# A mixture-of-experts result summed in DRAM by accumulating indirect writes instead of gathered per token

**Profiler page.** The page is one execution under the profiler, slowest core; times in us unless marked ns, Lnnn a source line. Parts: engine busy times, 40 slices in busy tenths (PEclk is TensorE's granted clock), DMA queues, the critical chain, the costliest instruction groups (busy, mean ns, idle before and its releaser), DMA issues.

```text
span 1236.9 us, 30942 instructions
## 1 busy us (share of the span) xinstructions
PE 1098.7 (89%) x10800; PEld 918.9 (74%) x10800; DVE 564.5 (46%) x1803; ACT 468.0 (38%) x1307; POOL 242.2 (20%) x297
## 2 busy tenths in 40 slices
PE   6997778999999999999995898799982999999956
PEld 5885455557999999999983676476652999999933
DVE  5885664542222222222224886478864222222343
ACT  4664652112222222222221555466641444444401
POOL 2221340540000000000005551133534000000054
PEclk9998988999999999999997999899975999999967
DMA  7331325243353118431346773111214535244334
GB/s 214 75 72 40 88 60 164 86 162 120 123 164 92 49 47 284 123 121 47 101 145 221 229 222 103 21 43 45 69 45 156 177 119 174 69 144 133 82 98 115
DMA packets 111936, 143.43 MB, mean 116 GB/s; under 512 B 49616, under 2 KB 97872, under 8 KB 106832
## 3 DMA queue, kind: packets, MB, share of 16 engines
q1 hardware_dynamic: 102896, 120.48, 32.7%
q0 software_dynamic: 6912, 18.88, 4.9%
q10 hardware_dynamic: 2016, 2.66, 0.7%
HBM read 108.67 MB, written 33.30 MB: 115 GB/s over the span
## 4 chain that ended last, share of the span: by engine, by line
PE 69%; DMA 7%; issue 5%; DVE 4%; ACT 4%; POOL 2%; SPq 1%; DVEq 0%; POOLq 0%
PE ps L1786 14%; PE pq L1786 7%; PE pk L1786 7%; PE pp L1795 7%; PE po L1795 6%; DMA W<-in_W 3%; PE py L1490 3%; PE pq L1490 2%; DMA GY<-expert_rows,packed 2%; PE ps L1520 2%; PE px L1476 2%; PE po L1632 2%; PE ps L1738 1%; PE pk L1644 1%; PE pp L1555 1%
## 5 line engine op out<-in xcount | busy, mean ns | idle before, releaser
L1401 DVE SCALAR_TENSOR_TENSOR HB<-ps,W,GS 128x128 f32<-128x128 f32 x414 | 126.1, 346 | 284.8 <-PE ps L1786 284.8
L1786 PE MATMUL ps<-XT,W 128*128 128x128 f32 x1656 | 219.3, 275 | 0.0
L1786 PEld LDWEIGHTS ps<-XT,W 128*128 128x128 f32 x1656 | 202.2, 193 | 0.0
L634 POOL DMA_INDIRECT GY<-expert_rows,packed x64 | 63.4, 991 | 640.5 <-DMA expert_rows<-YS 618.4
L671 ACT COPY XT<-px 128x256 f32<-128x256 f32 x146 | 54.3, 372 | 263.8 <-PE px L1476 262.7
L1786 PE MATMUL pq<-XT,W 128*128 128x128 f32 x832 | 111.5, 277 | 3.1 <-DMA W<-in_W 3.0
L1786 PE MATMUL pk<-XT,W 128*128 128x128 f32 x824 | 109.0, 275 | 1.6 <-DMA W<-in_W 1.6
L1786 PEld LDWEIGHTS pq<-XT,W 128*128 128x128 f32 x832 | 102.1, 193 | 5.0 <-issue 3.0
L890 ACT ACTIVATE GS<-pk,W 128x128 f32<-128x128 f32 x206 | 64.6, 364 | 106.0 <-PE pk L1786 106.0
L1786 PEld LDWEIGHTS pk<-XT,W 128*128 128x128 f32 x824 | 100.2, 192 | 1.9 <-DMA W<-in_W 1.8
L890 ACT ACTIVATE GS<-pq,W 128x128 f32<-128x128 f32 x208 | 65.2, 364 | 93.7 <-PE pq L1786 93.7
(11 more groups left out here) (221 smaller groups left out, 1803.0 us busy)
## 6 DMA issues: line engine op xcount, KB each, us to landing
W<-in_W SPq DMA_DIRECT2D x12, 1542.0 KB, 7.2
CXT<-in_ctxT SPq DMA_DIRECT2D x16, 1028.0 KB
XS<-sorted_rows SPq DMA_DIRECT2D x82, 128.0 KB, 2.0
b<-in_b SPq DMA_DIRECT2D x82, 128.0 KB, 3.2
expert_rows<-YS SPq DMA_DIRECT2D x82, 128.0 KB, 2.9
W<-in_W SPq DMA_DIRECT2D x9, 1028.0 KB, 5.7
W<-in_W SPq DMA_DIRECT2D x12, 768.0 KB, 5.8
v_rows<-VS SPq DMA_DIRECT2D x48, 136.0 KB
```

Of the source, the lines that this page charges most:

```text
L634: nc.gpsimd.indirect_dma_start(out=GY[:, t % 2, c, :], out_offset=None, in_=expert_rows[m], in_offset=bass.IndirectOffsetOnAxis(ap=packed[ ...
L1401: last = nc.vector.scalar_tensor_tensor(out=HB[:, u, 2 * r + i, :], in0=bank[3 + par][:, i * P:(i + 1) * P], scalar=bias, in1=GS[:, par, i ...
L1786: last = mm(bank[bk][:, i * P:(i + 1) * P], W1[:, u, col:col + P], XT[:, u, c, :], start=(c == 0), stop=(c == 1))
```

**Starting point.**

| what | value |
|---|---|
| median of 3 runs | 1237.08 us (1236.23 to 1237.48) |
| the profiled execution's own time | 1238.72 us |
| span of that execution | 1236.9 us |
| PE busy | 1098.7 us (89%) |
| DVE busy | 564.5 us (46%) |
| POOL busy | 242.2 us (20%) |
| chain that ended last | PE 69%, DMA 7%, issue 5%, DVE 4%, ACT 4%, POOL 2% |
| `W<-in_W`, 1028.0 KB, issue to landing | 5.7 us |
| gathers `GY<-expert_rows` by POOL, x64 | 63.4 us busy, 991 ns of one |
| scatters `sorted_rows<-XNA` by POOL, x64 | 62.9 us busy, 982 ns of one |

**Reference program.**

```python
gating = jax.nn.softmax(X @ Wg + bg, axis=-1)
top_k_indices = jnp.argsort(gating, axis=-1)[..., -TOPK:]          # TOPK = 2
h1 = jnp.einsum('bsd,edh->bseh', X, W1) + b1
h3 = jnp.einsum('bsd,edh->bseh', X, W3) + b3
h = jax.nn.silu(h1 * h3)
expert_outputs = jnp.einsum('bseh,eho->bseo', h, W2) + b2
topk_out = jnp.take_along_axis(expert_outputs, top_k_indices[..., None], axis=2)
topk_w = jnp.take_along_axis(gating, top_k_indices, axis=-1)
mixed = jnp.sum(topk_w[..., None] * topk_out, axis=2)
return mixed @ Wf + bf                                             # added to x by the caller
```

**Change tried.** Each row that is scattered for the second experts now has four more columns: the rank of the token's first expert, the difference of its two weights, its second weight and the token's number. From them VectorE works out, for each tile of expert rows, the weight and the destination row; it multiplies `YS` by the weight, and GpSimd adds the rows to a table `mixed` in DRAM that is ordered by token, by an indirect DMA that accumulates. Each of these adds waits for the one before it to land. Rows that pad a tile go to spare rows at the end of the table. The table is zeroed while the first experts are prepared. After the last add, three plain loads fetch the table, and the last projection transposes one tile ahead, with two sets of PSUM banks. The gathers, the weighing per token and two routing steps (`route_packed`, `route_weights`) of the second experts are gone.

```diff
-        sorted_rows = [nc.dram_tensor(f"sorted_rows{m}", ((CAP + 1) * e * P, D), F32).ap() for m, e in enumerate((E0, E1))]
+        sorted_rows = [nc.dram_tensor(f"sorted_rows{m}", ((CAP + 1) * e * P, WIDTH[m]), F32).ap() for m, e in enumerate((E0, E1))]
+        mixed = nc.dram_tensor("mixed", ((NT + 1) * P, D), F32).ap()
...
             def zero_spare_rows():
...
+                sp.dma_start(mixed.rearrange("(j p) d -> p j d", p=P), zeros[:, 0:D].unsqueeze(1).to_broadcast([P, NT + 1, D])
+                             ).then_inc(s_zero_rows, 16)
...
@@ SyncE, expert_step and experts
+                    if m == 1:
+                        need(sp, q["tail"], n_rows)
...
-                if live(st - 2, mid, n):
+                if m == 0 and live(st - 2, mid, n):
                     sp.wait_ge(q["y_sb"], st - 1)
...
+                if m == 1:
+                    for par in range(2):
+                        sp.wait_ge(q["y_out"][par], 16 * ((n + 1 - par) // 2))
+                    for i, (t0, t1) in enumerate(X_LOADS):
+                        sp.dma_start(XNA[:, t0:t1, 0:D], mixed.rearrange("(j p) d -> p j d", p=P)[:, t0:t1, :]).then_inc(s_x[i], 16)
+                    return
...
@@ GpSimd
+                if m == 1:
+                    pool.wait_ge(s_zero_rows, 48)
+                    for i in range(MOE[1]["n"]):
+                        add_results(i)
+                    return
...
-                for t in range(1 if m == 0 else NT):
-                    gather_results(m, t)
+                gather_results(0, 0)
+
+            def add_results(i):
+
+                q, u = ms[1], i % 2
+                pool.wait_ge(q["y_w"], i + 1)
+                if i > 0:
+                    pool.wait_ge(q["y_out"][1 - u], 16 * ((i - 1) // 2 + 1))
+                nc.gpsimd.indirect_dma_start(
+                    out=mixed, out_offset=bass.IndirectOffsetOnAxis(ap=token_at[:, u:u + 1], axis=0),
+                    in_=YS[:, u, :], in_offset=None, compute_op=ALU.add).then_inc(q["y_out"][u], 16)
...
@@ VectorE
+                if m == 1 and live(st - 1, mid, n):
+                    tail = row_tail[:, 1 - u, :]
+                    dve.wait_ge(q["tail"], st)
+                    nc.vector.scalar_tensor_tensor(out=part[:, 1 - u:2 - u], in0=tail[:, 0:1], scalar=slot_rank[:, one(row_tile(at, -1, n))],
+                                                   in1=tail[:, 1:2], op0=ALU.is_equal, op1=ALU.mult).then_inc(q["mix"], 1)
+                    nc.vector.tensor_copy(token_f[:, 1 - u:2 - u], tail[:, 3:4])
+                    dve.wait_ge(q["mix"], 2 * st - 1)
+                    nc.vector.tensor_tensor(share[:, 1 - u:2 - u], part[:, 1 - u:2 - u], tail[:, 2:3], ALU.add).then_inc(q["mix"], 1)
+                if m == 1 and live(st + 1, mid, n):
+                    need(dve, q["mix"], 2 * st)
+                    dve.wait_ge(q["xs"][1 - u], 16 * (at.half(1) + 1))
+                    nc.vector.tensor_copy(row_tail[:, 1 - u, :], XS[:, 1 - u, D:RW]).then_inc(q["tail"], 1)
...
+                    if m == 1:
+                        dve.wait_ge(q["mix"], 2 * st)
+                        nc.vector.tensor_copy(token_at[:, 1 - u:2 - u], token_f[:, 1 - u:2 - u])
+                        dve.wait_ge(q["y_sb"], st)
+                        nc.vector.tensor_scalar(YS[:, 1 - u, :], YS[:, 1 - u, :], share[:, 1 - u:2 - u], None, ALU.mult
+                                                ).then_inc(q["y_w"], 1)
...
             def final_step(at):
-                    dve.wait_ge(q["gy"][u], 32 * (at.half(0) + 1))
-                    need(dve, fin["xt_ps"], st - 1)
-                    nc.vector.tensor_scalar(XN[:, u, :], GY[:, u, 0, :], wts[:, 0, one(st)], None, ALU.mult
-                                            ).then_inc(q["mix"], 1)
-                    dve.wait_ge(q["mix"], 2 * st + 1)
-                    nc.vector.scalar_tensor_tensor(out=XN[:, u, :], in0=GY[:, u, 1, :], scalar=wts[:, 1, one(st)],
-                                                   in1=XN[:, u, :], op0=ALU.mult, op1=ALU.add).then_inc(q["mix"], 1)
...
-                    route_packed(1)
-                    route_weights(1)
...
@@ TensorE, final_step
                 if live(st, mid):
-                    need(pe, ms[1]["mix"], 2 * (st + 1))
+                    for i, (t0, _) in enumerate(X_LOADS):
+                        if t0 == st:
+                            pe.wait_ge(s_x[i], 32)
+                    need(pe, fin["xt_sb"], st - 1)
+                    transpose_tile(bank[3 * u][:, 0:2 * P], XNA[:, st, 0:D]).then_inc(fin["xt_ps"], 1)
+                if live(st - 1, mid):
                     need(pe, fin["xt_sb"], st)
-                    transpose_tile(bank[0][:, 0:2 * P], XN[:, u, :]).then_inc(fin["xt_ps"], 1)
-                    need(pe, fin["xt_sb"], st + 1)
-                    need(pe, fin["out"], st)
-                    project_rows(bank[1][:, 0:D], Wf, XT[:, u, :, :]).then_inc(fin["y_ps"], 1)
+                    need(pe, fin["out"], st - 2)
+                    project_rows(bank[1 + (1 - u)][:, 0:D], Wf, XT[:, 1 - u, :, :]).then_inc(fin["y_ps"], 1)
...
-                    token_steps(pe, final_step)
+                    alone(final_step, *range(NT + 1))
```

More of the change, by code:

```diff
@@ L42 @@
 CAP = NT + 1
+RW = D + 4
+WIDTH = (D, RW)
 GROUPS = (((0, 8), (8, 16)), ((0, 4), (4, 8), (8, 12), (12, 14), (14, 16)))
@@ L65, in constants @@
     ebase = np.broadcast_to(np.arange(E0, dtype=np.float32) * (CAP * P), (P, E0))
+    token = (np.arange(NT)[None, :] * P + p[:, None]).astype(np.float32)
+    dummy = (NT * P + p[:, None]).astype(np.float32)
     cols = [("ident", ident), ("row_mask", row_mask), ("causal", causal),
             ("before", before), ("cos", cos), ("sin", sin), ("row0", row0), ("tril", experts.reshape(P, -1)),
-            ("ranks", ranks), ("slots", slots), ("ebase", ebase)]
+            ("ranks", ranks), ("slots", slots), ("ebase", ebase), ("token", token), ("dummy", dummy)]
     at, where = 0, {}
@@ L105, in new_sem @@
             return ctx.enter_context(nc.semaphore(name))
-        sorted_rows = [nc.dram_tensor(f"sorted_rows{m}", ((CAP + 1) * e * P, D), F32).ap() for m, e in enumerate((E0, E1))]
-        expert_rows = [nc.dram_tensor(f"expert_rows{m}", (n * P, D), F32).ap() for m, n in enumerate((M0_TILES, M1_TILES))]
+        sorted_rows = [nc.dram_tensor(f"sorted_rows{m}", ((CAP + 1) * e * P, WIDTH[m]), F32).ap() for m, e in enumerate((E0, E1))]
+        expert_rows = nc.dram_tensor("expert_rows", (M0_TILES * P, D), F32).ap()
+        mixed = nc.dram_tensor("mixed", ((NT + 1) * P, D), F32).ap()
         v_rows = nc.dram_tensor("v_rows", (2, P, H * VE), F32).ap()
@@ L169, in build @@
         rows0 = sb("rows0", [P, 2, D])
-        XNA = sb("XNA", [P, NT, D])
+        XNA = sb("XNA", [P, NT, RW])
         Wr = [sb(f"Wr{m}", [P, C2, e]) for m, e in enumerate((E0, E1))]
@@ L179, in build @@
         pad_at = sb("pad_at", [1, E0], I32)
-        zeros = sb("zeros", [P, D])
+        zeros = sb("zeros", [P, RW])
         W1F, W1X = C2 * 2 * HR + 2 * HR // P, C2 * 2 * HX + 2 * HX // P
@@ L184, in build @@
         b2 = sb("b2", [P, 2, D])
-        XS = sb("XS", [P, 2, D])
+        XS = sb("XS", [P, 2, RW])
+        row_tail = sb("row_tail", [P, 2, RW - D])
+        part = sb("part", [P, 2])
+        share = sb("share", [P, 2])
+        token_f = sb("token_f", [P, 2])
+        token_at = sb("token_at", [P, 2], I32)
+        slot_rank = sb("slot_rank", [P, M1_TILES])
         GS = sb("GS", [P, 2, 2, P])
@@ L283, in build @@
                 "pos", "table", "pad", "scat", "xs", "w1", "w2", "b2", "t_ps", "t_sb", "g_ps", "a_ps", "gate_sb", "u", "hid", "y_ps", "y_sb",
-                "y_out", "gy", "mix"]
-        UNUSED = ((0, "shift"), (0, "u"))
+                "y_out", "gy", "mix", "tail", "y_w"]
+        UNUSED = ((0, "shift"), (0, "u"), (0, "tail"), (0, "y_w"), (1, "gy"))
         ms = [{n: [new_sem(f"m{m}_{n}{i}") for i in range(2)] if n in PAIRED else new_sem(f"m{m}_{n}") for n in MSEM if (m, n) not in UNUSED}
@@ L373, in clear_pads @@
                 at = eng.value_load(pad_at[0:1, e:e + 1], min_val=0, max_val=CAP * MOE[m]["E"] * P - P)
-                eng.dma_start(sorted_rows[m][bass.ds(at, P), :], zeros[:]).then_inc(ms[m]["pad"], 16)
+                eng.dma_start(sorted_rows[m][bass.ds(at, P), :], zeros[:, 0:WIDTH[m]]).then_inc(ms[m]["pad"], 16)
         block = ctx.enter_context(nc.Block())
@@ L458, in zero_spare_rows @@
                 for m, e in enumerate((E0, E1)):
-                    rows = sorted_rows[m][CAP * e * P:(CAP + 1) * e * P, :].rearrange("(p j) d -> p j d", p=P)
-                    sp.dma_start(rows, zeros[:].unsqueeze(1).to_broadcast([P, e, D])).then_inc(s_zero_rows, 16)
+                    rows = sorted_rows[m][CAP * e * P:(CAP + 1) * e * P, :].rearrange("(j p) d -> p j d", p=P)
+                    sp.dma_start(rows, zeros[:, 0:WIDTH[m]].unsqueeze(1).to_broadcast([P, e, WIDTH[m]])).then_inc(s_zero_rows, 16)
```

(60 more changed lines are left out.)

**Effect.** Faster: a run takes 1.8% less time than it did.

| what | before | after |
|---|---|---|
| median of 4 runs | 1237.28 us (1236.23 to 1242.19) | 1216.92 us (1215.84 to 1218.75) |
| ratio, 95% interval | | 0.9822 (0.98 to 0.9843) |
| span of the profiled execution | 1236.9 us | 1216.6 us (its own time 1218.75 us) |
| last bias add of the experts | 1177.91 us | 1182.21 us |
| from there to the end of the span | 59.0 us | 34.4 us |

The kernel is 1.8% faster. The stretch behind the last bias add lost 24.6 us; the work ahead of it ended 4.3 us later.

What follows compares the result with a forecast made beforehand. TensorE was taken to pace the experts to 1177.9 us and then a dense last loop: adds and load to near 1188, 34 us of tiles to 1222, 3.9 us to the end, 1226 us; 8 in 10 between 1215 and 1245.

Steps and rivals of the forecast that it cites:

- last bias add of the experts: End of the second experts: stays at 1177.91 us, TensorE setting the pace at 5.52 us a tile.
- 16 token tiles: Last loop, transposes and projections back to back: five tiles at 2.9 us, eleven at 1.8 us, 34 us, to 1222.
- from it to the first transposition: After the last bias add: a multiply, two serial adds, the last to 1185.5 us, and a load landing near 1188.
- to the end: After the last projection: 3.9 us, as in the old kernel, so the end is near 1226 us.
- The clock: Last loop: TensorE begins at 1.2 GHz, denser work holds 2.4; if low throughout, tail 46 us, time 1238 us.
- The accumulating write: GpSimd's indirect adds into the table: estimated to land in 4 us, against 2.4 us for a plain scatter.
- The rival outcome: Second experts: writes of about 6.5 us pace the 39 tiles, end near 1265 us; slower overall given 0.20.
- The load of tiles 4 to 15: Last loop: this megabyte-and-a-half load of the table lands while the first four tiles run.

**Why the prediction was right in direction, and too careful in size.**

The prediction gave 1226 us, range 1215 to 1245, faster; the kernel took 1216.92 us instead of 1237.28. The gain was 20 us where 11 were forecast. The mechanism was the one forecast: the tail without its gathers is a dense loop of TensorE, and all writes but the last two stay hidden under the experts. That the time lies inside the range, by 1.9 us, is in part luck: two misses worked against each other. The 16 token tiles took 13.3 us less than forecast, and the experts ended 4.3 us later than forecast; without the second miss the time would have been near 1212.6 us, outside the range.

**The main cause.** The stretch behind the last expert tile went from 59.0 to 34.4 us, because its 16 token tiles no longer wait for GpSimd's gathers nor for one another's projection. In the kernel before, projections followed each other every 2.85 us (1188.79 to 1231.55 us, 15 steps); after, every 1.08 us once the clock is up. Two runs divide the win. With the gathers kept and the projection fully pipelined nothing was won (ratio 1.0014, 0.9997 to 1.003): gather, landing, weighing and reuse of the buffer close a ring of 2.87 us a tile. With the table and its plain loads but a serial projection the ratio was 0.9949 (0.9913 to 0.9986), 1.88 us a tile at the higher clock in its trace. With both it is 0.9822 (0.98 to 0.9843). So two limits lay close together: the gathers, and the serial path of TensorE and ScalarE, which at the lower clock took 2.96 us a tile in the kernel before, as its timeline shows:

```profile
1191.76 2.07 PE L1490 MATMUL pq<-Wf,XT 128*128 128x256 f32 x4 [0.46 <-ACT XT L671]
...
1194.72 2.08 PE L1490 MATMUL pq<-Wf,XT 128*128 128x256 f32 x4 [0.46 <-ACT XT L671]
```

The larger part of the gain, 1.3 of 1.8%, appears only when both limits are gone.

**Term by term**, in the profiled execution:

| term | as predicted | measured |
|---|---|---|
| last bias add of the experts | 1177.9 us, unmoved | 1182.2 us |
| from it to the first transposition | 10 us | 11.0 us (to 1193.23) |
| 16 token tiles | 34 us | 20.7 us (to 1213.92) |
| to the end | 3.9 us | 2.7 us |
| sum | 1226 us | 1216.6 us |

- *The term that was mis-sized: the 16 token tiles, put at 34 us, took 20.7.* The prediction added a transposition and a projection as they lasted in the old loop, 0.69 + 2.08 us at the lower clock and 1.13 + about 0.4 us at the higher one, and then took 2.9 and 1.8 us for a tile; for the step from 1.53 to 1.8 us it gave no reason. In the dense stream the next instructions start before the modelled end of the last: a tile takes 2.19 us at the lower clock (transpositions at 1195.02 and 1197.21 us) and 1.08 us at the higher. Durations from a loop that waits for ScalarE's copy were used for a loop that does not; with the projection serial, 1.88 us a tile were measured at the higher clock.
- *The clock.* Five tiles (14.5 us) at the lower level were allowed, after the old trace, where it rose some 16 us after TensorE had begun again. It was granted at about 1197.4 us, 4 us after the first transposition; the first three tiles took 5.6 us, and the clock then held, as the prediction had said, with TensorE busy 16.52 of 16.60 us. With the measured pace the first five tiles come to 7.8 us instead of 14.5 and the other eleven to 11.9 us instead of 19.8; the last 1.0 us of the 20.7 is the last tile's projection.
- *The accumulating write, estimated at 4 us, took 3.8 us.* The rival outcome, writes of 6.5 us that pace the experts, did not come: a tile still took 5.52 us, and 30 of the 39 writes waited for VectorE's rows, not for the write before. The waits between them held up neither VectorE nor TensorE there, and the prediction was right to take them along; a page of the Trainium skill ("DMA: Bandwidth & Descriptors", section "Rules for kernel authors") says why a kernel keeps them: an accumulating write reads its destination and writes it later, and a write landing in between is lost. No run here left the waits out, so none shows the loss.
- *The load of tiles 4 to 15* took 7.4 us and landed near 1199.4 us, and tile 4 was transposed at 1199.88: in time, as predicted, by half a microsecond. The load of tiles 1 to 3 was not: TensorE waited 1.10 us for it at 1195.02 us.
- *What the prediction did not have*: the experts' end moved 4.3 us back. In the two traces 1.2 us of it come before the first weight load of the experts, 1.1 us between that load and the one that the third tile waits for, and 2.0 us behind it. Accumulation is not the cause of the last part: with plain writes it took 211.1 us, with accumulating ones 211.5 us and, with the last bias moved, 209.1 us. In single traces the part between the two loads takes 24.9 to 25.3 us in the four kernels with the table, and 23.8, 24.5 and 22.9 us in the kernel before and the two with gathers and a pipelined projection; the part behind it takes 209.1 to 211.5 us with the table and 208.9 to 210.3 us with the gathers. In all, the experts take 234.3 to 236.4 us with the table and 231.8 to 234.8 us with the gathers, 2.5 us more on the average. That the wider rows and their extra steps cost this is likely, but no run shows it. The first weight load itself goes out at 944.0 to 948.3 us in these seven traces, so the 1.2 us ahead of it are no larger than their scatter.
- *The last write was slow* (2.67 us to issue instead of 1.55) because VectorE added the last bias to `X` at the same time, for 4.42 us. With that addition moved away it took 1.55 us, and the loads went out 1.3 us sooner after the last bias add; the time did not show it (1216.65 against 1216.92 us). At its new place the addition held up a scatter of the routing instead, by 3.6 us.

**What to carry to other kernels.**

When a loop has two limits of nearly the same size, here 2.87 us of gathers and 1.9 to 3.0 us of serial projection (at the higher and the lower clock), taking away either one shows little or nothing (0 and 0.5%), and the pair pays (1.8%): look for the second limit before judging the first. Work that can be done under a busy engine (summing rows as they come, at 3.8 us a write beside 5.52 us of TensorE) may leave behind a loop so dense that the clock stays up, as it did here (granted clock 0.97 over the last 16.6 us of it). And price a pipelined loop by rows from a dense stretch, not by the durations that its instructions had while they waited; pipelining one engine can also close a new ring through another engine's program order, as the 3.94 us a tile and 1.1% of loss of one run showed.

**What the runs showed of the hardware.**

- A long VectorE addition of two operands in SBUF (4.42 us) holds up GpSimd's issue of an indirect DMA. In five kernels an issue that began during the addition ended a nearly fixed time after it: accumulating writes at 1188.79 us (1186.12 + 2.67), 1.44 us after 1187.35 (1182.93 + 4.42), and with a serial projection 1.42 us after; with plain writes 0.82 us after; in the kernel before its first gather 0.85 us after; and where the addition met a scatter 0.84 us after, so that its issue took 4.52 instead of 0.96 us. That is about the 1.55 and 0.95 us which an undisturbed issue takes in all. The Trainium skill's page "SBUF — State Buffer", section "SBUF: two separate sides", has this as an exclusive lock on a port pair that the two engines share: a VectorE operation with two SBUF inputs takes it too, against a GpSimd operation that reads SBUF, and the one that comes second waits for the whole of the other. These five rows agree.
- Where the issue begins first, a lock for its whole length does not show. In the kernel before, a VectorE operation with two operands in SBUF lay wholly inside a gather's issue, and neither took longer than elsewhere in that loop (0.48 and 0.95 us). Which part of an issue needs the ports, no run here shows.

```profile
1189.11 0.95 POOL L634 DMA_INDIRECT GY<-expert_rows,packed  x1 [0.30 <-issue]
...
1189.53 0.48 DVE L1421 SCALAR_TENSOR_TENSOR XN<-GY,wts,XN 128x256 f32<-128x256 f32 x1
```

- An accumulating indirect write of 128 rows of 1 KB landed in 3.8 us, and its issue took 1.55 us of GpSimd; a plain one from the same place took 3.0 and 0.95 us. The program had 10,992 packets in GpSimd's queue with accumulation and 7,248 without it: 96 more for each of the 39 writes.
